# Layer 1 attention: the softmax weights turned by 32x32 block transposes and an exchange through memory, instead of by TensorE

## The chip, the cores and the metric

One core of a Trainium2 chip runs the whole program. The metric is device time in microseconds: the median of three runs. Each time of a single instruction comes from one profiled execution.

## The reference, cut to what matters

Two layers, each attention and then a feed-forward part, on 8 sequences of 256 tokens with 512 features. The change lies in the attention of layer 1:

```python
H, KV, HD, HID = 32, 8, 128, 512        # 32 query heads, 8 key heads, 128 wide
q, k, v = x @ wq, x @ wk, x @ wv        # q and k are rotated (rope)
scores  = q @ k.T / sqrt(HD)            # causal mask
out     = softmax(scores) @ v           # four query heads share one k and v
y       = out @ wo
```

## The kernel before

The kernel works in fp32 precision by splitting an operand into a high half (fp32r, rounded by a copy) and a low half (the rest, by a subtraction); `product` is three matmuls: high with high, high with low, low with high. TensorE therefore needs both halves of everything it reads.

`attention1` runs 64 steps: 8 groups g (one key head and its four query heads) by 8 sequences b; step n works on n = 8g + b. Each engine has its program written out in order, and semaphores join them. In step n the engines do this:

- TensorE: `scores(n-1)` (two transposes of v at L1515, the fp32 matmuls of the first query tile at L1521, the products of the second), `project(n)` (k, v and the four q), `turn(n-1)` (twelve 128x128 fp32 transposes of the weights p into PSUM, L1533 to L1538), `rows(n-2)` (the output product), `values(n-1)` (weights by v).
- ScalarE: `outputs(n-2)` (high half of the attention output, L1628), `softmax(n-1)` (high half of V at L1635, eight exponentials at L1640), `projected` (v out of PSUM, L1646), `keys` (high half of k, L1650), `queries` (L1654), `turned(n-1)` (high half of the turned weights, L1661).
- VectorE: `scored(n-1)` (low half of the outputs L1712, low half of V L1722, eight masked reductions L1734), `keys(n)` (rotation, L47 to L49), `normalised(n-1)` (four `tensor_scalar` of 128x128 and four of 128x256 in place in SBUF, L1745), `queries(n, 0)` and `queries(n, 1)` (rotations, L47 to L49), `turned(n-1)` (three subtractions PSUM minus SBUF, L1767), `accumulate(n-2)` (L1773).
- GpSimd: the sum that ends the rotation of k (L1848), the low half of k (L1850), then for each pair of query heads the sum (L1453) and the low half (L1455).

TensorE's `scores(n)` waits for the last of GpSimd's low halves (q_lo 2n+2). `queries` of GpSimd waits for VectorE's rotation, and its two halves are separated by a copy of ScalarE.

Weights are loaded once per group. Between the last step of a group and the first of the next, ScalarE makes four high halves (`split_qkv`, L1605), GpSimd and VectorE make the low halves (L1447); two steps later `split_wo` does the same for the output weights. In the last group VectorE also computes layer norm statistics (L1784 to L1790) and the scaling (L1797), which waits for GpSimd's power (L1878).

The SyncE queue issues all DMAs. In `attention1` before, it carries two weight loads per group.

Of the kernel before, what the change touches and what calls it, by code (L numbers as in the profile page):

```python
# [1379 lines left out]
def attention1(nc, x2, x2T_hi, x2T_lo, w_attn, w_ffn, b2_row, cos, sin, mask, ident, stage, early, rows_t, raw1, b2, Y, x2T_stored, Wk, Wv, Wq, bank, turned_q, turned_k, vT, weights, handed, mhalf, begun):  # L1380
# [6 lines left out]
    with ExitStack() as ctx:  # L1387
# [14 lines left out]
        V = tuple(turned_q[:, i * S:(i + 1) * S].rearrange("p (t d) -> p t d", t=TT) for i in range(2))  # L1402
        p = rows_t[:, HG * S:HG * S + 3 * HG * P].rearrange("p (h t) -> p h t", h=HG)
        pT = pair("pT", [P, 3 * HG * P])
        o = turned_q[:, 2 * S:6 * S].rearrange("p (h t) -> p h t", h=HG), sb("o_lo", [P, HG, S], F32R)
# [5 lines left out]
        ffn_in, xt_in = sem("ffn_in"), {b: sem(f"xt_in{b}") for b in (2, 3)}  # L1411
        y_in, raw_in = sem("y_in"), sem("raw_in")
# [44 lines left out]
        @block.sync  # L1457
        def _(sp):
            for b in range(2, B):
# [5 lines left out]
                if b == 2:  # L1465
                    sp.dma_start(Y[:], x2).then_inc(y_in, 16)
            sp.dma_start(raw1[:], w_ffn[:, 0, 0:raw1.shape[1]]).then_inc(ffn_in, 16)
            sp.dma_start(b2[:], b2_row.partition_broadcast(P)).then_inc(ffn_in, 16)
            with sp.Fori(1, G) as g:
                sp.wait_ge(wo_lo, g)  # L1470
                sp.dma_start(raw, wa[:, g, 0:KV + QO]).then_inc(raw_in, 16)
                sp.wait_ge(wkv_lo, g)
                sp.wait_ge(wq0_lo, g)
                sp.wait_ge(wq1_lo, g)
                sp.dma_start(raw[:, 0:QO], wa[:, g, KV + QO:]).then_inc(raw_in, 16)
            sp.wait_ge(ffn_in, 32)

        @block.tensor
        def _(pe):
            def project(n, b, g):  # L1480
# [20 lines left out]
                for h in range(HG):  # L1501
                    if h % 2 == 0 and (not isinstance(n, int) or n >= 2):
                        pe.wait_ge(o_lo, 2 * n - 3 + h // 2)
                    for kt in range(KT):
                        mm = product(pe, bank[:, Q0 + h // 2, h % 2 * S:(h % 2 + 1) * S],
                                     halves(Wq, slice(None), kt, slice(h * HD, (h + 1) * HD)), xT(kt),
                                     kt == 0, kt == KT - 1)
                    if h % 2:
                        mm.then_inc(q_done, 1)

            def scores(m):
# [7 lines left out]
                pe.wait_ge(pT_lo, 3 * m)  # L1519
# [34 lines left out]
            def values(m, last=False):  # L1554
                pe.wait_ge(v_lo, m + 1)
                for i in range(2):
                    pe.wait_ge(pT_lo, 3 * m + 1 + i)
                    if not last:
                        pe.wait_ge(q_parts, 2 * m + 3 + i)
                    product(pe, bank[:, Q0 + i, :], halves(V, slice(None), 0), halves(pT, slice(None), slice(i * 512, i * 512 + 512)),  # L1560
                            True, False)
                pe.wait_ge(pT_lo, 3 * m + 3)
                for i in range(2):
                    out = bank[:, Q0 + i, :].rearrange("p (h s) -> p h s", h=2)[:, :, P:S]
                    x = halves(pT, slice(None), slice(1024 + i * 256, 1024 + i * 256 + 256))
                    x = tuple(a.rearrange("p (h s) -> p h s", h=2) for a in x)
                    mm = product(pe, out, halves(V, slice(None), 1), x, False, True)
                    mm.then_inc(o_done, 1)

            def step(n, b, g, g_rows):  # L1570
# [8 lines left out]
            step(1, 1, 0, 0)  # L1579
            pe.wait_ge(xt_in[2], 32)  # L1580
            step(2, 2, 0, 0)
            pe.wait_ge(xt_in[3], 32 * (B - 3))
            with pe.Fori(3, B) as b:
                step(b, b, 0, 0)
            with pe.Fori(1, G) as g:
                step(g * B, 0, g, g - 1)
                step(g * B + 1, 1, g, g - 1)
                with pe.Fori(2, B) as b:
                    step(g * B + b, b, g, g)
# [13 lines left out]
        def _(act):  # L1603
# [27 lines left out]
            def softmax(m):  # L1631
                act.wait_ge(v_turned, m + 1)
                if not (isinstance(m, int) and m == 0):
                    act.wait_ge(o_done, 2 * m)
                act.activation(V[0], bank[:, KVB, 0:S].rearrange("p (t d) -> p t d", t=TT), ACT.Copy).then_inc(v_hi, 1)  # L1635
# [20 lines left out]
            def turned(m):  # L1656
                for i in range(3):
                    act.wait_ge(p_turned, 3 * m + 1 + i)
                    if i == 0 and not (isinstance(m, int) and m == 0):
                        act.wait_ge(o_done, 2 * m)  # L1660
                    act.activation(pT[0][:, i * D:(i + 1) * D], bank[:, S0 + i, :], ACT.Copy).then_inc(pT_hi, 1)  # L1661

            def step(n):
                if not isinstance(n, int) or n >= 2:
                    outputs(n - 2)
                softmax(n - 1)
                projected(n)
                keys(n)
                if isinstance(n, int) and n == 1:
                    turned(n - 1)  # L1670
                    queries(n, 0)
                else:
                    queries(n, 0)
                    turned(n - 1)
                queries(n, 1)

            step(1)
            split_wo(0, first=True)
            step(2)
            with act.Fori(3, B) as b:  # L1680
                step(b)
            with act.Fori(1, G) as g:
                split_qkv(g)
                step(g * B)
                step(g * B + 1)
                split_wo(g)
                with act.Fori(2, B) as b:
                    step(g * B + b)
            outputs(STEPS - 2)
            softmax(STEPS - 1)  # L1690
            act.wait_ge(ffn_in, 32)
# [4 lines left out]
            turned(STEPS - 1)  # L1696
# [6 lines left out]
        def _(dve):  # L1703
# [11 lines left out]
            def scored(m, outputs_of=None):  # L1715
# [6 lines left out]
                dve.tensor_tensor(V[1], bank[:, KVB, 0:S].rearrange("p (t d) -> p t d", t=TT),  # L1722
                                  V[0].bitcast(F32), ALU.subtract).then_inc(v_lo, 1)
# [39 lines left out]
            def turned(m):  # L1763
                for i in range(3):
                    dve.wait_ge(pT_hi, 3 * m + 1 + i)
# [33 lines left out]
            def step(n, b_rows, split=None, complete=None):  # L1799
                scored(n - 1, None if isinstance(n, int) and n < 2 else n - 2)  # L1800
# [6 lines left out]
                turned(n - 1)  # L1807
                if not isinstance(n, int) or n >= 2:
                    accumulate(n - 2, b_rows)
# [3 lines left out]
            step(1, None)  # L1813
            dve.wait_ge(y_in, 16)
            with dve.Fori(2, B - 1) as b:
                step(b, b - 2)
            step(B - 1, B - 3, split=1)
            with dve.Fori(1, G - 1) as g:
                step(g * B, B - 2)
                step(g * B + 1, B - 1)  # L1820
                with dve.Fori(2, B - 1) as b:
                    step(g * B + b, b - 2)
                step(g * B + B - 1, B - 3, split=g + 1)
            step((G - 1) * B, B - 2)
            step((G - 1) * B + 1, B - 1)
            step((G - 1) * B + 2, 0)
            with dve.Fori(3, B) as b:
                step((G - 1) * B + b, b - 2, complete=b - 3)
                normalise(b - 3)
            scored(STEPS - 1, STEPS - 2)  # L1830
            normalised(STEPS - 1)
            statistics(B - 3)
            turned(STEPS - 1)
            accumulate(STEPS - 2, B - 2)
# [10 lines left out]
        def _(pool):  # L1845
            def step(n):
# [3 lines left out]
                pool.tensor_tensor(k[1], k32, k[0].bitcast(F32), ALU.subtract).then_inc(k_lo, 1)  # L1850
                for i in range(2):
# [14 lines left out]
            def group(g):  # L1866
# [3 lines left out]
                step(g * B + 1)  # L1870
                split_wo(g)
                with pool.Fori(2, B) as b:
# [13 lines left out]
            step((G - 1) * B + 1)  # L1886
            split_wo(G - 1)
            step((G - 1) * B + 2)
            pool.wait_ge(mhalf_set, 1)
            with pool.Fori(3, B) as b:  # L1890
                step((G - 1) * B + b)
                rescale(b - 3)
# [348 lines left out]
def two_layers(nc, ins, out):  # L2241
# [4 lines left out]
    with ExitStack() as ctx:  # L2246
        def sb(name, shape, dt=F32):
# [22 lines left out]
        Y, raw1, b2 = sb("Y", [P, NT, D]), sb("raw1", [P, 2 * KT * P + 2]), sb("b2", [P, D])  # L2270
        attention1(nc, x2.rearrange("p b t d -> p (b t) d"), x2T_hi, x2T_lo, ins["w_attn1"], ins["w_ffn1"], ins["b2"],
                   cos1, sin1, mask, ident, stage, early, rows, raw1, b2, Y, x2T_stored, Wk1, Wv1, Wq1, bank, turned_q, turned_k, vT1, weights, handed, mhalf, begun)
# [75 lines left out]
```

## Time and profile before

| what | value |
|---|---|
| median of 3 runs | 2186.04 us (2185.71 to 2186.43) |
| the profiled execution's own time | 2187.78 us |
| its span in the trace | 2186.0 us |
| granted TensorE clock, mean | 0.991 |
| busy in the span: TensorE, VectorE, ScalarE, GpSimd | 97%, 69%, 49%, 34% |
| steps 1 to 63 of `attention1` | about 541 to 1795 us |

The span is the part of an execution between the first and the last instruction; the 1.8 us between it and the execution's own time lie around it. A busy share is a mean over three different stages (layer 0, attention 1, feed-forward 1).

### The profile page before, as it was taken

To read this page: it belongs to the slowest core of one execution; us is meant where nothing else is said; L and a number is where in the kernel's file an instruction comes from. 1 tells how busy PE (TensorE), PEld (TensorE's weight loads), DVE (VectorE), ACT (ScalarE), POOL (GpSimd) and SP (SyncE) were. 2 spreads that over 40 slices of the span, in tenths; PEclk is the share of its full clock that TensorE was granted. 3 is DMA by queue.
4 is the path that set the end of the run, shared out by engine and by line. 5 is a ranking of instruction groups with operands and counts; after the bars stand their busy time and mean duration, and the time that the engine had idled before them with its cause. 6 is when DMAs were issued, how large, how long until landed. Compare 5 with 4: busy or idle time off the path is not lost. (4 is left out here: it accounts for less than half of the span.)

```text
span 2186.0 us, 45039 instructions
## 1 busy us (share of the span) xinstructions
PE 2129.5 (97%) x14656; PEld 1868.8 (85%) x14656; DVE 1502.5 (69%) x4832; ACT 1067.4 (49%) x2791; POOL 739.6 (34%) x656
## 2 busy tenths in 40 slices
PE   7899999998999999999999999999999999999998
PEld 5677777766899999999999999999999997888886
DVE  5466666665777778777777777778787895333336
ACT  6888887883444434444445345444444443222222
POOL 5454454422323333324324324234233235110011
PEclk9999999999999999999999999999999999999999
DMA  2121101123500000000000001001000000100002
GB/s 92 40 69 49 48 10 38 39 78 114 229 0 20 30 0 19 29 0 19 29 0 19 29 0 47 1 0 48 0 0 19 0 0 30 30 22 26 19 19 77
DMA packets 19833, 73.06 MB, mean 33 GB/s; under 512 B 2624, under 2 KB 3136, under 8 KB 17600
## 3 DMA queue, kind: packets, MB, share of 16 engines
q1 hardware_dynamic: 19776, 72.36, 9.3%
q8 instruction: 28, 0.46, 0.1%
q14 instruction: 29, 0.24, 0.0%
HBM read 55.57 MB, written 16.78 MB: 33 GB/s over the span
## 5 line engine op out<-in xcount | busy, mean ns | idle before, releaser
L1640 ACT ACTIVATE kept_rows<-kept_rows,a_nmax 128x128 f32<-128x128 f32 (+1 forms) x512 | 227.4, 446 | 63.1 <-DVE a_nmax L1734 61.9
L986 DVE CUSTOM_DVE_ANT_0 kept_weights<-bank,kept_mask 128x256 f32<-128x256 f32 (+1 forms) x512 | 152.1, 353 | 126.7 <-issue 79.5
L1654 ACT ACTIVATE kept_turned_q<-kept_rows 128x256 fp32r<-128x256 f32 x126 | 52.8, 419 | 362.7 <-POOL kept_rows L1453 362.7
L1453 POOL TENSOR_TENSOR kept_rows<-kept_rows,kept_weights 128x512 f32<-128x512 f32 x126 | 163.6, 1298 | 190.4 <-DVE kept_weights L49 190.4
L1848 POOL TENSOR_TENSOR kept_weights<-kept_weights 128x256 f32<-128x256 f32 x63 | 46.6, 740 | 511.3 <-DVE kept_weights L49 511.3
L26 PE MATMUL bank<-a_XT_hi,kept_Wq_lo 128*128 (+1 forms) x768 | 214.4, 279 | 0.0
L25 PE MATMUL bank<-a_XT_lo,kept_Wq_hi 128*128 (+1 forms) x768 | 214.4, 279 | 0.0
L24 PE MATMUL bank<-a_XT_hi,kept_Wq_hi 128*128 (+1 forms) x768 | 214.4, 279 | 0.0
L24 PE MATMUL bank<-a_Wo_hi,kept_turned_q 128*128 128x512 f32 x512 | 206.8, 404 | 0.0
L25 PE MATMUL bank<-a_Wo_lo,kept_turned_q 128*128 128x512 f32 x512 | 201.2, 393 | 0.0
L26 PE MATMUL bank<-a_Wo_hi,a_o_lo 128*128 128x512 f32 x512 | 200.5, 392 | 0.0
L757 ACT ACTIVATE kept_weights<-kept_weights,l_nmax 128x256 f32<-128x256 f32 (+1 forms) x512 | 191.2, 454 | 10.0 <-DVE l_nmax L986 9.4
L1745 DVE TENSOR_SCALAR kept_rows<-kept_rows,a_rinv 128x128 f32<-128x128 f32 (+1 forms) x512 | 169.7, 392 | 4.5
L1712 DVE TENSOR_TENSOR a_o_lo<-bank,kept_turned_q 128x512 fp32r<-128x512 f32 x128 | 88.4, 691 | 94.0 <-ACT kept_turned_q L1628 82.6
L1734 DVE CUSTOM_DVE_ANT_0 kept_rows<-bank,kept_mask 128x128 f32<-128x128 f32 (+1 forms) x512 | 151.1, 352 | 0.0
L24 PEld LDWEIGHTS bank<-a_XT_hi,kept_Wq_hi 128*128 128x128 f32 x768 | 144.3, 188 | 0.0
L25 PEld LDWEIGHTS bank<-a_XT_lo,kept_Wq_hi 128*128 128x128 f32 x768 | 144.3, 188 | 0.0
L26 PEld LDWEIGHTS bank<-a_XT_hi,kept_Wq_lo 128*128 128x128 f32 x768 | 144.3, 188 | 0.0
L1628 ACT ACTIVATE kept_turned_q<-bank 128x512 fp32r<-128x512 f32 x128 | 69.1, 590 | 126.2 <-PE bank L26 126.2
L1767 DVE TENSOR_TENSOR a_pT_lo<-bank,a_pT_hi 128x512 fp32r<-128x512 f32 x192 | 120.7, 685 | 12.8 <-ACT a_pT_hi L1661 12.7
L24 PE MATMUL bank<-kept_turned_q 128*128 128x256 f32 (+1 forms) x384 | 128.2, 334 | 0.0
L26 PE MATMUL bank<-kept_turned_q 128*128 128x256 f32 (+1 forms) x384 | 122.1, 318 | 0.0
(352 smaller groups left out, 6612.9 us busy)
## 6 DMA issues: line engine op xcount, KB each, us to landing
kept_stage<-w_attn SPq DMA_DIRECT2D x7, 1536.0 KB, 6.1
kept_stage<-w_attn SPq DMA_DIRECT2D x8, 1024.0 KB, 4.8
kept_raw<-w_ffn SPq DMA_DIRECT2D x8, 513.0 KB, 3.5
kept_rows<-xT SPq DMA_DIRECT2D x8, 512.0 KB, 5.7
l_X<-x SPq DMA_DIRECT2D x8, 512.0 KB, 3.9
x<-l_X SPq DMA_DIRECT2D x16, 256.0 KB, 2.0
x2T_hi<-kept_stage SPq DMA_DIRECT2D x8, 512.0 KB, 4.3
x2T_lo<-kept_stage SPq DMA_DIRECT2D x8, 512.0 KB, 5.2
```

The lines of the kernel that those rows point to most:

```text
L24: pe.matmul(out, w[0], x[0], start=first, stop=False)
L25: pe.matmul(out, w[0], x[1], start=False, stop=False)
L26: return pe.matmul(out, w[1], x[0], start=False, stop=last)
L757: act.activation(t, t, ACT.Exp, bias=nmax[:, st, j:j + 1], scale=-1.0).then_inc(exp_done, 1)
L986: dve.tensor_tensor_reduce(t, src, msk, -SCALE, BIG, ALU.add, ALU.min, nmax[:, st, j:j + 1]).then_inc(masked, 1)
L1453: eng.tensor_tensor(q32[:, hs, :], q32[:, hs, :], tmp[:, hs, :], ALU.add).then_inc(q_rot, 1)
L1628: act.activation(o[0][:, 2 * i:2 * i + 2, :], bank[:, Q0 + i, :].rearrange("p (h s) -> p h s", h=2), ACT.Copy).then_inc(o_hi, 1)
L1640: act.activation(t, t, ACT.Exp, bias=nmax[:, j:j + 1], scale=-1.0, accum_out=rsum[:, j:j + 1]).then_inc(exp_done, 1)
L1712: dve.tensor_tensor(dst, bank[:, Q0 + i, :].rearrange("p (h s) -> p h s", h=2), o[0][:, 2 * i:2 * i + 2, :].bitcast(F32), ALU.subtract).th ...
L1734: dve.tensor_tensor_reduce(t, src, msk, -SCALE, BIG, ALU.add, ALU.min, nmax[:, j:j + 1]).then_inc(masked, 1)
L1745: dve.tensor_scalar(t, t, rinv[:, half * HG + h:half * HG + h + 1], None, ALU.mult).then_inc(p_ready, 1)
L1767: dve.tensor_tensor(pT[1][:, c], bank[:, S0 + i, :], pT[0][:, c].bitcast(F32), ALU.subtract).then_inc(pT_lo, 1)
```

## The change

The twelve TensorE transposes of a step go (except in the last step, 63). In their place VectorE transposes each 32x32 block of the weights inside SBUF (three `transpose` of 128x512), one DMA of 768 KB writes them to a buffer in memory, and four DMAs of 192 KB bring them back with the blocks exchanged, in runs of 1536 bytes. ScalarE makes the high half from SBUF (`blocks_high`), GpSimd the low half (`blocks_low`: three subtractions with two SBUF inputs of 128x512), placed between the low half of k and the query rotations. The product with v moves a step later: `values(n-2)` instead of `values(n-1)`, and with it `rows(n-3)`, `outputs(n-3)`, `accumulate(n-3)`. V gets a second buffer. `split_wo` moves a step later. The loads for the feed-forward part go behind the last exchange.

```diff
         @block.sync
+            def blocks_out(m):
+                sp.wait_ge(p_turned, 3 * m + 3)
+                if m > 0:
+                    sp.wait_ge(pT_in, 64 * m)
+                sp.dma_start(p_blocks, blocks).then_inc(p_out, 16)
+            def blocks_in(m):
+                sp.wait_ge(p_out, 16 * m + 16)
+                if m > 0:
+                    sp.wait_ge(o_done, 2 * m)
+                for i in range(P // BL):
+                    dst = pT[1][i * BL:(i + 1) * BL, :].bitcast(F32).rearrange("p (a r) -> p a r", a=P // BL)
+                    sp.dma_start(dst, p_lines[i]).then_inc(pT_in, 16)
+            for m in range(STEPS - 1):
+                blocks_out(m)
+                blocks_in(m)
+                if m % B == 2 and m // B + 1 < G:
+                    load_qkv(m // B + 1)
+                if m % B == B - 1:
+                    load_wo(m // B + 1)
         @block.tensor
             def scores(m):
-                pe.wait_ge(pT_lo, 3 * m)
+                pe.wait_ge(masked, 8 * m)
             def step(n, b, g, g_rows, odd):
                 scores(n - 1)
                 project(n, b, g)
-                turn(n - 1)
-                rows(n - 2, g_rows)
-                values(n - 1)
+                rows(n - 3, g_rows)
+                values(n - 2, odd)
...
             scores(STEPS - 1)
+            rows(STEPS - 3, G - 1)
+            values(STEPS - 2, 0)
+            turn(STEPS - 1)
             rows(STEPS - 2, G - 1)
-            turn(STEPS - 1)
-            values(STEPS - 1, last=True)
+            values(STEPS - 1, 1, by_block=False)
         @block.scalar
+            def blocks_high(m):
+                act.wait_ge(pT_in, 64 * m + 64)
+                act.wait_ge(o_done, 2 * m)
+                for i in range(3):
+                    c = slice(4 * i, 4 * i + 4)
+                    act.activation(pT_by_block[0][:, c], pT_by_block[1][:, c].bitcast(F32), ACT.Copy).then_inc(pT_hi, 1)
             def step(n, odd):
-                outputs(n - 2)
-                softmax(n - 1)
+                outputs(n - 3)
+                softmax(n - 1, 1 - odd)
                 projected(n)
                 keys(n)
+                blocks_high(n - 2)
                 queries(n, 0)
-                turned(n - 1)
                 queries(n, 1)
         @block.vector
+            def blocks_turned(m):
+                dve.wait_ge(p_ready, 8 * m + 8)
+                dve.wait_ge(p_out, 16 * m)
+                for c, keys_of in ((slice(0, 8, 2), slice(2 * P, 3 * P)), (slice(1, 8, 2), slice(0, P)), (slice(8, 12), slice(P, 2 * P))):
+                    dve.transpose(p_sent[:, c], p[:, :, keys_of].rearrange("p h (s q) -> p h s q", q=BL)).then_inc(p_turned, 1)
             def step(n, odd, b_rows, split=None, complete=None):
                 scored, keys, normalised, queries 0, queries 1
+                blocks_turned(n - 1)
                 statistics(complete)
-                turned(n - 1)
-                accumulate(n - 2, b_rows)
+                accumulate(n - 3, b_rows)
         @block.gpsimd
+            def blocks_low(m):
+                for i in range(3):
+                    pool.wait_ge(pT_hi, 3 * m + 1 + i)
+                    c = slice(4 * i, 4 * i + 4)
+                    t = pT_by_block[1][:, c]
+                    pool.tensor_tensor(t, t.bitcast(F32), pT_by_block[0][:, c].bitcast(F32), ALU.subtract).then_inc(pT_lo, 1)
             def step(n):
                 sum and low half of k
+                blocks_low(n - 2)
                 for i in range(2):
                     rotate_queries(pool, n, i)
```

## Rows read from the trace of the kernel before

**Rows 1.** Stretches: span, busy us of PE, PEld, DVE, ACT, POOL, granted clock, DMA.
```profile
1000.00:1200.00 200.00, 200.00 (x1430) 187.35 (x1429) 156.78 (x441) 88.20 (x271) 70.88 (x67) 1.00 0.05 18
```
**Rows 2.** Line L1722, once a step: min/median/max ns, first and last start.
```profile
L1722 DVE TENSOR_TENSOR kept_turned_q<-bank,kept_turned_q x64: 424/425/426, 540.8 to 1795.1; 128x256 fp32r<-128x256 f32 x64
```
**Rows 3.** TensorE's timeline of one step: start us, length us, what.
```profile
1017.80 0.38 PE L1515 MATMUL bank<-kept_ident,kept_vT 128*128 128x128 f32 x2
...
1028.86 0.27 PE L1533 MATMUL bank<-kept_ident,kept_rows 128*128 128x128 f32 x1
...
1030.09 0.48 PE L24 MATMUL bank<-a_Wo_hi,kept_turned_q 128*128 128x512 f32 x1
1030.41 0.39 PE L25 MATMUL bank<-a_Wo_lo,kept_turned_q 128*128 128x512 f32 x1
...
1037.79 0.38 PE L1515 MATMUL bank<-kept_ident,kept_vT 128*128 128x128 f32 x2
```
**Rows 4.** VectorE's timeline of the same step.
```profile
1019.12 0.42 DVE L1722 TENSOR_TENSOR kept_turned_q<-bank,kept_turned_q 128x256 fp32r<-128x256 f32 x1
...
1020.54 0.69 DVE L1712 TENSOR_TENSOR a_o_lo<-bank,kept_turned_q 128x512 fp32r<-128x512 f32 x1 [0.17 <-PE bank L26]
...
1027.07 1.42 DVE L1745 TENSOR_SCALAR kept_rows<-kept_rows,a_rinv 128x256 f32<-128x256 f32 x4
1028.40 0.68 DVE L47 TENSOR_TENSOR kept_rows<-bank,kept_cos 128x512 f32<-128x512 f32 x1
...
1032.83 1.89 DVE L1767 TENSOR_TENSOR a_pT_lo<-bank,a_pT_hi 128x512 fp32r<-128x512 f32 x3 [0.22 <-ACT a_pT_hi L1661]
```
**Rows 5.** ScalarE's timeline of the same step: the high half of k.
```profile
1026.30 0.42 ACT L1650 ACTIVATE kept_turned_q<-kept_weights 128x256 fp32r<-128x256 f32 x1 [2.34 <-POOL kept_weights L1848]
```
**Rows 6.** GpSimd's timeline of the same step.
```profile
1026.80 0.74 POOL L1850 TENSOR_TENSOR kept_turned_q<-kept_weights,kept_turned_q 128x256 fp32r<-128x256 f32 x1 [0.53 <-ACT kept_turned_q L1650]
1030.56 1.30 POOL L1453 TENSOR_TENSOR kept_rows<-kept_rows,kept_weights 128x512 f32<-128x512 f32 x1 [3.02 <-DVE kept_weights L49]
...
1034.91 0.74 POOL L1455 TENSOR_TENSOR kept_turned_q<-kept_rows,kept_turned_q 128x256 fp32r<-128x256 f32 x1 [0.53 <-ACT kept_turned_q L1654]
```
**Rows 7.** VectorE: one `tensor_scalar` beside GpSimd, and the last step's four, alone.
```profile
1007.36 0.62 DVE L1745 TENSOR_SCALAR kept_rows<-kept_rows,a_rinv 128x256 f32<-128x256 f32 x1
1799.83 1.14 DVE L1745 TENSOR_SCALAR kept_rows<-kept_rows,a_rinv 128x256 f32<-128x256 f32 x4
```
**Rows 8.** Feed-forward part: GpSimd pair alone, GpSimd pair and VectorE pair together.
```profile
1822.79 2.52 POOL L2217 TENSOR_TENSOR kept_Y<-kept_Y,kept_b 128x512 f32<-128x512 f32 x2
1824.02 3.00 POOL L2217 TENSOR_TENSOR kept_Y<-kept_Y,kept_b 128x512 f32<-128x512 f32 x2
1824.35 3.21 DVE L2147 TENSOR_TENSOR kept_turned_q<-f_h,kept_turned_q 128x512 fp32r<-128x512 f32 x2 [0.22 <-ACT kept_turned_q L2067]
```
**Rows 9.** Lines L2147 and L2217: min/median/max ns.
```profile
L2147 DVE TENSOR_TENSOR kept_turned_q<-f_h,kept_turned_q x32: 683/692/1782, 1824.3 to 2158.3; 128x512 fp32r<-128x512 f32 x32
L2217 POOL TENSOR_TENSOR kept_Y<-kept_Y,kept_b x16: 1272/1295/2278, 1821.6 to 1855.1; 128x512 f32<-128x512 f32 x16
```
**Rows 10.** ScalarE at a group's start (step begins at 997.81) and two steps later.
```profile
995.27 0.64 ACT L1605 ACTIVATE kept_Wk_hi<-kept_stage 128x512 fp32r<-128x512 f32 x1 [0.21 <-issue]
998.25 1.05 ACT L1628 ACTIVATE kept_turned_q<-bank 128x512 fp32r<-128x512 f32 x2
1035.96 1.92 ACT L1605 ACTIVATE a_Wo_hi<-kept_stage 128x2048 fp32r<-128x2048 f32 x1 [1.13 <-PE bank L26]
```
**Rows 11.** DMA issues: KB each, median us from issue to landing.
```profile
x2T_lo<-kept_stage SPq DMA_DIRECT2D x8, 512.0 KB, 5.2
kept_stage<-w_attn SPq DMA_DIRECT2D x8, 1024.0 KB, 4.8
```
**Rows 12.** TensorE: start of the last `scores`, and the last product of `attention1`.
```profile
1793.69 0.38 PE L1515 MATMUL bank<-kept_ident,kept_vT 128*128 128x128 f32 x2
1813.08 0.40 PE L26 MATMUL bank<-a_Wo_hi,a_o_lo 128*128 128x512 f32 x1
```

More of the change, by code:

```diff
@@ L1552, in rows, with values @@
                     mm.then_inc(y_done, 1)
-            def values(m, last=False):
+            def values(m, slot, by_block=True):
+                v = V[slot]
                 pe.wait_ge(v_lo, m + 1)
@@ L1557, in values @@
                     pe.wait_ge(pT_lo, 3 * m + 1 + i)
[L1558 to L1561, printed above, removed]
+                    if not isinstance(m, int) or m < STEPS - 2:
+                        pe.wait_ge(q_parts, 2 * m + 5 + i)
+                    if by_block:
+                        x = tuple(t[:, 4 * i:4 * i + 4] for t in pT_by_block)
+                        out = bank[:, Q0 + i, :].rearrange("p (c a q) -> p c a q", c=4, q=BL)
+                    else:
+                        x = halves(pT, slice(None), slice(i * 512, i * 512 + 512))
+                        out = bank[:, Q0 + i, :]
+                    product(pe, out, halves(v, slice(None), 0), x, True, False)
                 pe.wait_ge(pT_lo, 3 * m + 3)
@@ L1695, in _ @@
             ins.then_inc(w1_hi, 1)
-            turned(STEPS - 1)
             outputs(STEPS - 1)
@@ L1827, in _ @@
[L1827 to L1830, printed above, removed]
-            normalised(STEPS - 1)
+            step(1, 1, None)
+            dve.wait_ge(xt_in[2], 48)
+            step(2, 0, None)
+            step(3, 1, 0)
+            step(4, 0, 1)
+            step(5, 1, 2)
+            step(6, 0, 3)
+            step(7, 1, 4, split=1)
+            with dve.Fori(1, G - 1) as g:
+                step(g * B, 0, B - 3)
+                step(g * B + 1, 1, B - 2)
+                step(g * B + 2, 0, B - 1)
+                step(g * B + 3, 1, 0)
+                step(g * B + 4, 0, 1)
+                step(g * B + 5, 1, 2)
+                step(g * B + 6, 0, 3)
+                step(g * B + 7, 1, 4, split=g + 1)
@@ new lines, in _ @@
+            step((G - 1) * B, 0, B - 3)
+            step((G - 1) * B + 1, 1, B - 2)
+            step((G - 1) * B + 2, 0, B - 1)
+            step((G - 1) * B + 3, 1, 0)
+            for b in range(4, B):
+                step((G - 1) * B + b, b % 2, b - 3, complete=b - 4)
+                normalise(b - 4)
+            scored(STEPS - 1, 1, STEPS - 3)
+            normalised(STEPS - 1)
+            accumulate(STEPS - 3, B - 3)
+            outputs(STEPS - 2, 0)
+            outputs(STEPS - 2, 1)
@@ L1870, in group @@
                 step(g * B + 1)
+                if not isinstance(g, int):
+                    step(g * B + 2)
                 split_wo(g)
-                with pool.Fori(2, B) as b:
+                with pool.Fori(2 if isinstance(g, int) else 3, B) as b:
                     step(g * B + b)
@@ L1886, in _ @@
             step((G - 1) * B + 1)
+            step((G - 1) * B + 2)
             split_wo(G - 1)
-            step((G - 1) * B + 2)
+            step((G - 1) * B + 3)
             pool.wait_ge(mhalf_set, 1)
-            with pool.Fori(3, B) as b:
+            with pool.Fori(4, B) as b:
                 step((G - 1) * B + b)
-                rescale(b - 3)
+                rescale(b - 4)
+            blocks_low(STEPS - 2)
+            rescale(B - 4)
             rescale(B - 3)
```

179 lines of the change are left out of this document (97 added, 82 removed).

## Prediction, written before the result

> **What bounds the kernel now.** I read the page's slices first, then the busy times by stretch, then the timelines of one step, engine by engine. In the steps of `attention1` TensorE is busy all the time, at the full clock (1.00, the 2.4 GHz level), and VectorE 78% [rows 1]. L1722 runs once a step: (1795.1 - 540.8) / 63 = 19.91 us a step [rows 2]. So a step is as long as TensorE's work, and a microsecond taken from it is gained only as long as the chain through the other engines ends in time. The chain I call positions of is that of the step that starts at 1017.80; a position is the time since then. v and q come from TensorE, ScalarE finishes the exponentials, VectorE rotates k, GpSimd and ScalarE make its halves (the low half of k runs from 9.00 to 9.74), VectorE's `normalised` runs from 9.27, the q rotation from 10.60, GpSimd takes it up at 12.76 and its last q_lo ends at 17.85 [rows 4 to 6]. `scores` of the next step needs that at 19.99 + 0.2 [rows 3]: 2.3 us of slack.
>
> **What is removed.** The twelve transposes take from 1028.86 to 1030.09, 1.23 us, and the product behind them is followed after 0.32 us, where two products of 512 columns otherwise stand 0.23 apart (0.09 more) [rows 3]. So TensorE's step is 19.91 - 1.32 = 18.59 us. Over 62 steps that is 82 us, if nothing takes TensorE's place. The strided operand of `values` I cost at nothing: it has runs of 32 elements and no row shows a price; at a tenth of its 2.1 us it would be 0.2 us a step (13 us in all). I keep that for the range.
>
> **What is added, and whether it is hidden.**
> VectorE: three transposes for three subtractions of 0.60 each (1.89 us for three that overlap, so (1.89 - 0.69) / 2 = 0.60 apart) [rows 4]. The trace has no block transpose. Nearest below is a `tensor_scalar` of 256 columns, 0.27 apart ((1.14 - 0.34) / 3) [rows 7]; nearest above, twice the subtraction, 1.2. I take 0.60: same columns, one input.
> ScalarE: three copies from SBUF for three from PSUM. Rows of 512 columns from SBUF take 0.64 [rows 10], so this is even.
> DMA: 768 KB out, then in. 512 KB out took 5.2 us beside another, 1024 KB in took 4.8 [rows 11]; four issues add about 1 us. I take 9 us, with 6.5 and 13 as bounds. The blocks leave at about position 16.7 (19.7 below), ScalarE wants them at 8.9 of the next step (end of its copy of k, [rows 5]). In steps of 20.6 us that leaves 20.6 - 19.7 + 8.9 = 9.8 us: hidden, by a little. The weight loads queue behind the exchange on SyncE and are needed many microseconds later.
> GpSimd: three more subtractions of two SBUF inputs with 512 columns. Two of that form take 2.52 us, 1.24 apart [rows 8], so 3.7 us. They are written behind the low half of k (9.74), in a gap that ends at 12.76 [rows 6]: alone they would end at 13.5, and q_lo at 13.5 + (17.85 - 12.76) = 18.6. That is still in time for 18.6 + 0.2.
>
> But they aren't alone. VectorE's `tensor_scalar` of 256 columns took 0.62 beside GpSimd's low half of k, four of them 1.14 alone and 1.42 with one GpSimd operation beside [rows 4, 7]: the first stood until GpSimd let go. In the feed-forward part two GpSimd subtractions took 3.00 instead of 2.52 and two VectorE operations 3.21 instead of 1.3, by turns [rows 8, 9]. So three `tensor_scalar`s are left when `blocks_low` begins at 9.70, and each stands behind one whole GpSimd operation: GpSimd starts at 9.7, 11.0 and 12.3 and lets go at about 13.4; the last of the four then runs, and the q rotation starts at 13.6 instead of 10.60, 3.0 us late. GpSimd's rotation starts at 15.76, q_lo ends at 17.85 + 3.0 = 20.85, and the step is 20.85 - 0.2 = 20.6 us. TensorE would idle 2 us of it. Against 19.91 this costs 0.7 x 62 = 44 us. The Trainium skill ("SBUF — State Buffer", section "SBUF: two separate sides") says the same: the port pair that VectorE and GpSimd share is an exclusive lock, held for the whole instruction, by a VectorE operation in a 2-port mode or with two SBUF inputs. By that rule the three GpSimd operations block; it speaks against this change, and what it gives is the sum above. The page on VectorE ("VectorE: DVE Perf Modes", section "The three transpose paths") gives 311 ns for a 128x128 bf16 block transpose; scaled by four, an estimate, 1.2 us for 512 columns; that would be the rival on VectorE below.
>
> **Moved work.** (a) At a group's start ScalarE makes four high halves, 995.27 to 998.34, before the outputs [rows 10]. Before, they fell into the time in which TensorE still had work. Now they start when the chain has just ended (20.85 less the 0.74 of q_lo and a gap: 20.1), so end at 23.1; the outputs and V (1.45 us) put V_hi at 24.6, position 4.0 of the next step, VectorE's L1722 there instead of at 1.32. About 0.25 of it is absorbed by the wait ahead of the second output half. 2.4 us x 7 groups = 17. (b) `split_wo`, 1.92 us [rows 10], in the same way: 20.1 + 1.9 + 1.45 = 23.4, position 2.8, so 1.2 us x 7 = 9. (c) In the last group VectorE's scaling waits for GpSimd's power, behind q_lo: about 1 us in four steps, 4 us. (d) The ends. One `rows` and one `values` move from the first steps to the tail. At the front that gains nothing, since those steps are as long as the chain (1 us at most). At the tail everything before is 19.6 us (1793.69 to 1813.3) [rows 12]; now: `scores` and `rows` 8.2; low halves of step 62 by 12.0 (blocks in at 7.6, a copy, three subtractions), values 12.8, turn 14.1, outputs split 14.3, rows 19.9, values 22.0, transposes of Y 23.7, rows 29.3. That is 9.7 more.
>
> **The sum.** -1 + 44 + 17 + 9 + 4 + 10 = +83 on the span of 2186.0, that is 2269; the profiled execution's own time, 2187.8, is 1.8 above its span and the median of runs, 2186.04, equals the span, so 2269 for the median too.
>
> **Rivals.**
> 1. GpSimd and VectorE don't disturb each other here, or the blocks come so late that they miss `normalised`. TensorE stays the bound at 18.6: -1.31 x 62 = -81, with the 39 of moved work: 2144. For it: L2217's median is 1295 with VectorE busy beside it [rows 9] (but there mostly with PSUM operands). Against: rows 7 and 8. It decides when a step is shorter than 19.91 - 39 / 62 = 19.3. Chance 0.15.
> 2. GpSimd stands aside until all four `tensor_scalar`s are done (L2217's longest, 2278, waited for two operations in a row [rows 9]): it starts at 10.6, ends at 14.4, q_lo at 19.5, step 19.3: -38 + 39 = 2187. Chance 0.17.
> 3. The exchange is late. If the blocks land after `normalised` (D above some 12 us), GpSimd starts behind them and the step is 13.0 + D/2: with D = 14, 20.0 us: +6 + 39 = 2231. Chance 0.12.
> 4. VectorE is the bound: transposes at 1.2 us. Its step then ends at 13.6 + 4.2 (rotations) + 3.6 + 1.2 (sums) + 0.6 (output) = 23.2, where L1722 wants 20.6 + 1.3: step about 21.7, +112 + 15 = 2313. GpSimd stretched further by the turns gives 21.2 and 2305. Chance 0.12.
> 5. My forecast, the turns: 2269, its own range 2245 to 2290. Chance 0.44.
>
> **The numbers.** Range 2180 to 2312: rivals 2, 3, 5 and most of 4; it leaves out rival 1 and the tail of 4, under 2 in 10. A change of 0.2%, 4.4 us, is what the runs could tell from none. Faster by more: rival 1 and a part of 2, 0.21. Within: rest of 2, 0.11. Slower: 0.68.
>
> **What would show it.** In the changed trace: no L1533 lines but in the last step; TensorE's idle time ahead of the fp32 matmuls of `scores`, released by GpSimd's q_lo, about 2 us a step; `tensor_scalar`s with a maximum of over 1 us; L1722 20.6 us apart, and some 2.4 us more at each group's start. It is wrong if the `tensor_scalar`s keep their 0.42, if the idle ahead of `scores` is small or is released by a DMA, or if the transposes take over 0.7.

## The result, and the profile after

| | before | after |
|---|---|---|
| median of the runs, us | 2186.23 (2185.71 to 2188.8, 4 runs) | 2310.19 (2308.45 to 2316.02, 4 runs) |
| the profiled execution's own time, us | 2187.78 | 2311.45 |
| its span, us | 2186.0 | 2309.7 |
| mean granted clock | 0.991 | 0.985 |

The changed kernel is slower: ratio 1.0569, 95% interval 1.0548 to 1.059, or 124 us. The forecast was 2269 us, in a range of 2180 to 2312. The sign and the mechanism were right. The size came out 41 us higher, 2 us inside the range's upper end, and above the 2245 to 2290 that I gave my own forecast alone.

I read the page's head first: busy time and share of each engine, then the busy tenths of VectorE, GpSimd and TensorE in 40 slices.

```profile
PE 2097.7 (91%) x13900; PEld 1793.9 (78%) x13900; DVE 1680.1 (73%) x4832; ACT 1067.5 (46%) x2791; POOL 979.7 (42%) x845
...
PE   6999999987798998898898898889889888999998
...
DVE  4566666666688888888888888888888896433336
...
POOL 5554444333445544454454454454454542311011
```

TensorE's row has 8s in the stretch that belongs to `attention1`, where before it was busy all the time. The same stretch as in [rows 1] shows how much:

```profile
1000.00:1200.00 200.00, 179.69 (x1231) 162.47 (x1230) 171.69 (x405) 81.47 (x252) 97.55 (x88) 1.00 0.29 87
```

TensorE stands idle for 20 of 200 us, at the full clock. VectorE went from 157 to 172 us busy and GpSimd from 71 to 98. L1722 is L1781 now; its first and last start give (1905.3 - 540.9) / 63 = 21.66 us a step on average, after 19.91 [rows 2]:

```profile
L1781 DVE TENSOR_TENSOR kept_turned_q<-bank,kept_turned_q x64: 408/425/426, 540.9 to 1905.3; 128x256 fp32r<-128x256 f32 x64
```

One step shows the cause; it is the last of a group, so only its end differs from the ordinary one before it (997.28 to 1018.23, 20.94 us). First VectorE (the lines answer to [rows 4]; L1745 is L1804, the transposes are L1828):

```profile
1018.23 0.43 DVE L1781 TENSOR_TENSOR kept_turned_q<-bank,kept_turned_q 128x256 fp32r<-128x256 f32 x1 [0.64 <-PE bank L1552]
...
1024.80 1.24 DVE L1804 TENSOR_SCALAR kept_rows<-kept_rows,a_rinv 128x128 f32<-128x128 f32 x4
...
1026.16 4.53 DVE L1804 TENSOR_SCALAR kept_rows<-kept_rows,a_rinv 128x256 f32<-128x256 f32 x4
1030.61 0.68 DVE L47 TENSOR_TENSOR kept_rows<-bank,kept_cos 128x512 f32<-128x512 f32 x1
...
1034.85 1.90 DVE L1828 STREAM_TRANSPOSE kept_ffn_first<-kept_rows 128x512 f32<-128x512 f32 x3
```

Then GpSimd in the same step (to [rows 6]; L1936 is the low half of k, L1930 the low halves of the blocks, L1461 q_lo):

```profile
1025.90 0.75 POOL L1936 TENSOR_TENSOR kept_turned_q<-kept_weights,kept_turned_q 128x256 fp32r<-128x256 f32 x1 [0.53 <-ACT kept_turned_q L1698]
1026.61 3.93 POOL L1930 TENSOR_TENSOR a_pT_lo<-a_pT_lo,a_pT_hi 128x512 fp32r<-128x512 f32 x3
1032.77 1.30 POOL L1459 TENSOR_TENSOR kept_rows<-kept_rows,kept_weights 128x512 f32<-128x512 f32 x1 [2.23 <-DVE kept_weights L49]
...
1037.11 0.73 POOL L1461 TENSOR_TENSOR kept_turned_q<-kept_rows,kept_turned_q 128x256 fp32r<-128x256 f32 x1 [0.53 <-ACT kept_turned_q L1702]
```

And TensorE at the end of that step (to [rows 3]): the `scores` wait for q_lo.

```profile
1037.97 1.15 PE L1552 MATMUL bank<-kept_weights,kept_rows 128*128 128x128 f32 x8 [1.18 <-POOL kept_turned_q L1461]
```

The four `tensor_scalar`s of 256 columns took 1.42 us; they take 4.53, while GpSimd makes its three low halves. GpSimd pays little: its three take 3.93 us, after 3.7 estimated alone. The q rotation follows 3.1 us late and q_lo ends 19.61 us after L1781 (1037.84 - 1018.23), where it ended 16.53 after L1722 before (1035.65 - 1019.12) [rows 4, 6]. Here a group's start follows, and the next L1781 is at 1043.31. In the ordinary steps of the same trace q_lo ends 19.58 to 19.62 us after L1781 too, the next L1781 comes 1.33 us behind it, and the step is 20.93 us.

The exchange is hidden in such a step. SyncE's queue shows the blocks in and the next blocks out:

```profile
1019.10 1.73 SPq L1479 DMA_DIRECT2D a_pT_lo<-p_blocks  x4
1036.77 0.34 SPq L1470 DMA_DIRECT2D p_blocks<-kept_ffn_first  x1
```

and the page's list of DMA issues the size and the median time to landing:

```profile
p_blocks<-kept_ffn_first SPq DMA_DIRECT2D x63, 768.0 KB, 3.2
a_pT_lo<-p_blocks SPq DMA_DIRECT2D x252, 192.0 KB, 3.7
```

The blocks that this step takes in left at 1015.84, and the last of the four parts landed at 1024.58: 8.7 us, where I took 9. ScalarE comes to them at 1025.72. Hidden, by 1.1 us.

Last, the waits of all engines from 620 to 1720 us (engine, line and what it waited for: us in total, times, longest us):

```profile
PE bank L1552 <- POOL kept_turned_q L1461: 59.7, 51, 1.2
...
PE bank L24 <- DVE kept_weights L49: 32.6, 50, 1.0
```

The first is the wait I had forecast. The second is a product of `values`, which waits for the q rotation to leave the banks that it writes: TensorE's 1.8 us of idle time a step is split over two places, but both are the same lateness.

The 123.7 us by stretches, from the times between one L1781 (L1722) and the next:

| stretch | forecast | measured |
|---|---|---|
| steps 1 and 2 | -1 | +10.3 |
| ordinary lengthening of the later steps | +44 (0.7 in each of 62) | +60 (57 steps, 1.06 each) |
| what is more at 7 group starts and `split_wo` | +26 (3.7 each) | +29 (4.1 each) |
| the last four steps (1.06 each is 4.2 of it) | +4 | +10.5 |
| behind the last L1781 | +10 | +13.4 |

Three of the 29 us are the clock's. At five of the seven group starts TensorE waits 3.0 to 3.3 us for L1781, the low half of V; behind three of these waits the granted clock falls, and the step takes 21.7 us instead of 20.7. The same 4 us of such a step, in a group where it fell and in the next one, where it did not (column eight is the clock):

```profile
870.10:874.10 4.00, 3.44 (x20) 3.47 (x21) 3.23 (x19) 3.35 (x15) 1.07 (x1) 0.70 0.37 72
1043.30:1047.30 4.00, 3.43 (x29) 3.46 (x30) 3.24 (x19) 3.33 (x15) 0.96 (x1) 1.00 0.37 85
```

### The profile page after: what moved, and what is told of

It reads as the page before. It is cut to its first block and busy times, and to the rows that moved or that the text cites. A ratio compares the mean times of both kernels' runs of the same rounds, so it can differ in the third digit from the quotient of the medians.

```text
span 2309.7 us, 43393 instructions
## 1 busy us (share of the span) xinstructions
PE 2097.7 (91%) x13900; PEld 1793.9 (78%) x13900; DVE 1680.1 (73%) x4832; ACT 1067.5 (46%) x2791; POOL 979.7 (42%) x845
## 3 DMA queue, kind: packets, MB, share of 16 engines
q1 hardware_dynamic: 65136, 171.47, 23.6%
## 5 line engine op out<-in xcount | busy, mean ns | idle before, releaser
L1804 DVE TENSOR_SCALAR kept_rows<-kept_rows,a_rinv 128x128 f32<-128x128 f32 (+1 forms) x512 | 358.5, 759 | 4.5
L1930 POOL TENSOR_TENSOR a_pT_lo<-a_pT_lo,a_pT_hi 128x512 fp32r<-128x512 f32 x189 | 247.7, 1337 | 19.6 <-ACT a_pT_hi L1710 19.6
L24 PE MATMUL bank<-a_Wo_hi,kept_turned_q 128*128 128x512 f32 x512 | 201.9, 394 | 1.1 <-DVE a_o_lo L1771 1.1
L1552 PE MATMUL bank<-kept_weights,kept_rows 128*128 128x128 f32 x504 | 73.4, 289 | 74.1 <-POOL kept_turned_q L1461 70.2
L24 PE MATMUL bank<-a_pT_hi,kept_turned_q 128*128 128x512 f32 (+1 forms) x256 | 94.7, 370 | 50.7 <-DVE kept_weights L49 38.1
L1552 PEld LDWEIGHTS bank<-kept_weights,kept_rows 128*128 128x128 f32 x504 | 61.8, 193 | 88.7 <-issue 88.7
L24 PE MATMUL bank<-kept_turned_q 128*128 128x256 f32 (+1 forms) x384 | 129.0, 336 | 0.0
```

The source lines that it names most:

```text
L24: pe.matmul(out, w[0], x[0], start=first, stop=False)
L1552: mm = pe.matmul(bank[:, SQ0, h * P:(h + 1) * P], q32[:, h, 0:P], k32[:, 0:P], start=True, stop=True)
L1804: dve.tensor_scalar(t, t, rinv[:, half * HG + h:half * HG + h + 1], None, ALU.mult).then_inc(p_ready, 1)
L1930: pool.tensor_tensor(t, t.bitcast(F32), pT_by_block[0][:, c].bitcast(F32), ALU.subtract).then_inc(pT_lo, 1)
```

## The experiments

All ratios are against runs of the kernel before on the same chip (2187.2 us in the first four experiments, 2187.5 in the last four). "Step" is the time between two L1781 (L1722) in the middle of a group.

**1. GpSimd's low halves out.**

```diff
-pool.tensor_tensor(t, t.bitcast(F32), pT_by_block[0][:, c].bitcast(F32), ALU.subtract).then_inc(pT_lo, 1)
+hi = pT_by_block[0][:, c]
+pool.tensor_tensor(t[:, 0, 0, 0:16], t[:, 0, 0, 0:16].bitcast(F32), hi[:, 0, 0, 0:16].bitcast(F32), ALU.subtract).then_inc(pT_lo, 1)
```

> The changed kernel, with GpSimd's three low halves of the blocks cut from 128x512 to 128x16 each (the rest of the low half is left out, so this part of the product is not computed). Everything else stays: the block transposes, the exchange through memory, ScalarE's high halves, the order on every engine. Theory (GpSimd's low halves and VectorE's four 128x256 scalings take turns at SBUF): the scalings fall from 4.5 us together to about 1.4, the query rotation and q_lo come 3.1 us earlier, TensorE becomes the bound, the ordinary step falls from 20.93 us to 18.6 to 18.9, and the whole to about 2180 us (2165 to 2195). Rival A (the exchange lands late and sets the step): the step stays at 20.9, the whole at 2305 to 2310. Rival B (TensorE pays for the block-wise operand): step 20.9, whole 2305 to 2310.

Measured: 2153.01 us, ratio 0.9843 (0.9823 to 0.9863). The step is 18.60 us. VectorE's four scalings in one of them, and two of GpSimd's three small operations:

```profile
1014.96 1.42 DVE L1804 TENSOR_SCALAR kept_rows<-kept_rows,a_rinv 128x256 f32<-128x256 f32 x4
...
1015.41 0.56 POOL L1931 TENSOR_TENSOR a_pT_lo<-a_pT_lo,a_pT_hi 128x16 fp32r<-128x16 f32 x2
```

The scalings are back at 1.42 us and the step is the 18.59 that I had worked out for TensorE without `turn`. Exchange, block transposes, one-step delay and the block-wise operand of `values` were all still there. So rivals A and B fall, and 157 us hang on three GpSimd operations. The total is 27 us below what I expected, and below my range. Part of it is the step, at the lowest of the 18.6 to 18.9 that I gave; and I had not counted that the steps at group starts and in the last group lose more than an ordinary one (3.1 instead of 2.3 us: 21.8 after 24.9, 19.31 after 22.42).

**2. The four scalings on ScalarE.** GpSimd's low halves stay whole.

```diff
 # VectorE, normalised: only the half with 128 columns is left
-t = p[:, h, 0:2 * P] if half else p[:, h, 2 * P:3 * P]
+if half: continue
+t = p[:, h, 2 * P:3 * P]
 # ScalarE, behind blocks_high and ahead of queries
+act.wait_ge(rinv_done, 2 * m + 2)
+for h in range(HG):
+    t = p[:, h, 0:2 * P]
+    act.activation(t, t, ACT.Copy, scale=rinv[:, HG + h:HG + h + 1]).then_inc(p_ready, 1)
```

> The changed kernel, with the four 128x256 scalings of each step moved from VectorE to ScalarE, behind its high halves of the blocks; GpSimd's three low halves stay whole and in their place. Theory (turn-taking at SBUF): nothing of VectorE runs beside the low halves any more, so the query rotation starts on time; GpSimd's query sums then stand about 1.1 us late behind the low halves, q_lo ends 17.6 us after V_lo instead of 19.6, step about 18.9 to 19.2, whole about 2190 us (2178 to 2202). Rival C (GpSimd's own queue is simply 3 us longer, and the scalings beside it do not matter): the step stays at 20.9 and the whole within 10 us of 2310. Rivals A and B as in the first run: 2305 to 2310.

Measured: 2186.89 us, ratio 0.9999 (0.9989 to 1.0009). From the timelines of one step, first ScalarE's four scalings:

```profile
1069.68 1.70 ACT L1716 ACTIVATE kept_rows<-kept_rows,a_rinv 128x256 f32<-128x256 f32 x4
```

then GpSimd's three low halves and its first query sum:

```profile
1068.99 3.80 POOL L1940 TENSOR_TENSOR a_pT_lo<-a_pT_lo,a_pT_hi 128x512 fp32r<-128x512 f32 x3
1072.74 1.30 POOL L1459 TENSOR_TENSOR kept_rows<-kept_rows,kept_weights 128x512 f32<-128x512 f32 x1
```

and the query rotation of VectorE beside them:

```profile
1068.71 0.69 DVE L47 TENSOR_TENSOR kept_rows<-bank,kept_cos 128x512 f32<-128x512 f32 x1 [0.20 <-DVE a_rinv L1808]
1069.42 0.69 DVE L48 TENSOR_TENSOR kept_weights<-bank,kept_sin 64x512 f32<-64x512 f32 x1
```

GpSimd does the same work in the same place, the rotation beside it (one input in PSUM) keeps its 0.69 us, and the step is 18.60. So it isn't GpSimd's longer queue (rival C): it is the pair of VectorE's all-SBUF scaling and GpSimd. My 18.9 to 19.2 for the step was too high: VectorE reaches its rotation earlier than in the kernel before, and GpSimd's sums, right behind the low halves, end in time. The whole met its 2190 since what the steps gave more, the group starts took: they are 24.9 us, and the trace shows a wait there that the changed kernel has hardly (1.0 us in all), up to 2.8 us of ScalarE's at each of 6 group starts (16.0 us in all):

```profile
1154.21 0.63 ACT L1653 ACTIVATE kept_Wk_hi<-kept_stage 128x512 fp32r<-128x512 f32 x1 [2.84 <-issue]
```

**3. The kernel before, with three GpSimd subtractions behind the low half of k.** Nothing of the change.

```diff
 pool.tensor_tensor(k[1], k32, k[0].bitcast(F32), ALU.subtract).then_inc(k_lo, 1)
+for t in (raw1[:, 0:D], raw1[:, D:2 * D], b2[:]):
+    pool.tensor_tensor(t, t, t, ALU.subtract)
```

> The kernel before, with three GpSimd subtractions 128x512 of SBUF tiles (fp32) behind the low half of k in the 56 steps of groups 1 to 7, and nothing else of the change: no exchange, no block transposes, no new order. (They write over the first weights of the feed-forward part, so its result is not computed rightly.) Theory (turn-taking): the four 128x256 scalings beside them go from 1.42 us to about 4.5; here the turn of the weights on TensorE waits for them, some 2.8 us in each of the 56 steps, so the step goes from 19.87 to about 22.5 and the whole to about 2335 us (2310 to 2345). Rival C (only GpSimd's queue grows, by 3.0 us, and the slack before q_lo sets the step is 2.2): scalings stay at 1.42, step 19.9 to 20.7, whole 2186 to 2232.

Measured: 2379.5 us, ratio 1.0878 (1.0857 to 1.09). Most of the steps are 23.6 to 23.8 us, some 22.15. VectorE in one of the long ones:

```profile
1271.01 3.76 DVE L1745 TENSOR_SCALAR kept_rows<-kept_rows,a_rinv 128x256 f32<-128x256 f32 x4
```

and GpSimd:

```profile
1271.45 2.14 POOL L1853 TENSOR_TENSOR kept_raw<-kept_raw 128x512 f32<-128x512 f32 x2
1273.54 1.08 POOL L1853 TENSOR_TENSOR kept_b<-kept_b 128x512 f32<-128x512 f32 x1
```

The turn-taking appears in the old kernel too, from GpSimd's work alone: 3.76 us for the four scalings, three of which start 1.05 us apart, one GpSimd operation (shorter here: one tile is both inputs). The price was higher than expected, above my range of 2310 to 2345, and the granted clock says why. Two stretches of a step, behind 1.95 us in which TensorE waited for the scalings:

```profile
1251.20:1254.40 3.20, 3.20 (x14) 3.10 (x15) 3.13 (x5) 0.00 (x0) 1.22 (x1) 0.52 0.00 0
1254.40:1257.40 3.00, 3.00 (x14) 2.39 (x14) 2.78 (x6) 2.28 (x5) 2.04 (x3) 0.94 0.00 0
```

After that wait TensorE ran for some 3 us at 0.52, in effect the 1.2 GHz level. That makes a step of 22.15 one of 23.7: of 3.85 us a step, 2.0 to 2.05 are the wait (95.0 us in 47 waits), 1.6 the clock, and some 0.2 what TensorE loses besides when it starts again.

**4. The first exchange ahead of the large loads.**

```diff
 for b in range(2, B):
     # ... loads of XT[b], and Wo's raw weights for b == 2
-    if b == 2: sp.dma_start(Y[:], x2).then_inc(xt_in[2], 16)
+    if b == 4: blocks_out(0); blocks_in(0)
+sp.wait_ge(xt_in[2], 32)
+sp.dma_start(Y[:], x2).then_inc(xt_in[2], 16)
```

(VectorE waits for Y one step later, TensorE for the input alone.)

> The changed kernel, with the first exchange issued ahead of the start's large loads (blocks 5 to 7 of the input and the 4 MB of Y behind it) instead of behind all of them. Theory (the first exchange stood in the queue behind some 10 MB, and step 2 took 28.9 us for it): step 2 falls to 21 to 22, the whole by 7 us, to about 2303 us (2300 to 2305), ordinary steps unchanged. Rival (those loads are then late themselves, and step 3 waits for them): step 3 grows by what step 2 gives back, whole within 2 us of 2310.

Measured: 2304.14 us, ratio 1.0538 (1.052 to 1.0556). In the changed kernel step 2 had these waits (558 to 592 us):

```profile
ACT a_pT_hi L1710 <- DMA a_pT_lo<-p_blocks: 10.3, 1, 10.3
...
PE bank L24 <- POOL a_pT_lo L1930: 9.8, 1, 9.8
```

They are gone, the first three steps took 63.0 us instead of 72.9, and the last L1781 starts 6.45 us earlier. The forecast total was right by sign and size, its way was not: step 2 fell to 24.0 us and not to 21 to 22, step 3 gave 3.1 us and step 1 gave 1.9. Step 1 has no exchange to wait for; there TensorE no longer waits for Y (7.4 us before), which the moved waits did and not the exchange. The remaining 3.4 us were lost in steps behind group starts. In the changed kernel the clock fell behind three of the five long waits there, and here behind all five, behind two of them for twice as long (21.5 to 21.7 and 22.5 us, instead of 20.7 with the full clock). Why the clock fell in more groups is open.

**5. One of the three low halves out.**

```diff
 hi = pT_by_block[0][:, c]
+if i == 2:
+    t, hi = t[:, 0, 0, 0:16], hi[:, 0, 0, 0:16]
 pool.tensor_tensor(t, t.bitcast(F32), hi.bitcast(F32), ALU.subtract).then_inc(pT_lo, 1)
```

> The changed kernel, with only the last of GpSimd's three low halves cut from 128x512 to 128x16 (that third of the low half is left out). Theory (one scaling of VectorE waits out one operation of GpSimd, about 1.04 us longer each): one of the three slow scalings goes back to its own pace, the step falls from 20.93 us by 1.04 to about 19.9, the whole to about 2245 us (2238 to 2253). Rival (any GpSimd work there costs the same, or the last of the three does not matter): the step stays above 20.5, or falls at once to 18.6 (2153).

Measured: 2253.01 us, ratio 1.0298 (1.0278 to 1.0319). The step is 19.91 us, 1.02 less, and the four scalings take 3.49 us, 1.04 less:

```profile
1005.95 3.49 DVE L1804 TENSOR_SCALAR kept_rows<-kept_rows,a_rinv 128x256 f32<-128x256 f32 x4
```

So each GpSimd operation costs one scaling one turn. The total is 8 us above the middle of what I gave, at the range's upper end. Some 4 us of that lie in two steps behind group starts, where the clock fell here (21.5 us) and not in the changed kernel (20.7), and 2 us in the first three steps, which lost 1.3 us together instead of three times 1.04.

**6. All repairs together.** Experiments 2 and 4, and at a group's start:

```diff
 # ScalarE
-split_qkv(g)            # high halves of Wk, Wv, Wq, then outputs and V
+split_kv(g)             # high halves of Wk, Wv
 outputs(n - 3)
 act.activation(V[slot][0], ...).then_inc(v_hi, 1)
+split_q(g)              # high halves of Wq
 # VectorE: split_wq(g) behind V's low half instead of behind accumulate
```

> The second experiment (four 128x256 scalings on ScalarE) together with the fourth (first exchange ahead of the start's large loads), and at the start of each group ScalarE takes the outputs and the values of the last step between its high halves of Wk, Wv and those of Wq, with VectorE's low half of Wq behind its low half of the values. Theory: 2187 less 6 us for the start, less about 1.7 us in each of 7 group starts, where TensorE waited 5.7 us: about 2169 us (2160 to 2178), with group-start steps of about 23.2 us instead of 24.9. Rival (the group start is set by GpSimd's low halves of Wq, and the reordering gives nothing there): 2181 (2178 to 2184).

Measured: 2164.68 us, ratio 0.9891 (0.9875 to 0.9908): faster than both kernels, by 23 us than the one before. Ordinary steps are 18.60 us, TensorE is busy for 197 of 200 us, and the group starts are 21.7 us:

```profile
1000.00:1200.00 200.00, 196.87 (x1334) 182.02 (x1333) 148.01 (x400) 104.55 (x311) 108.08 (x101) 0.98 0.33 101
```

The group starts gave nearly twice what I forecast (3.2 us instead of 1.7); the step behind them took 0.9 of it back (20.75 on the average instead of 19.85, at a lower clock for a part of it in both kernels). What TensorE waits for there now is GpSimd's low half of Wv (17.9 us at 6 group starts, 680 to 1660 us):

```profile
PE bank L24 <- POOL kept_Wv_lo L1453: 17.9, 6, 3.1
```

**7. The three subtractions of experiment 3, behind the query rotations.**

```diff
 for i in range(2):
     rotate_queries(pool, n, i)
+for t in (raw1[:, 0:D], raw1[:, D:2 * D], b2[:]):
+    pool.tensor_tensor(t, t, t, ALU.subtract)
```

> The kernel before with the same three GpSimd subtractions as in the third experiment, placed behind the two query rotations of the step instead of ahead of them (in 51 steps). There VectorE has no scaling to do beside them, only operations with an input in PSUM. Theory (turn-taking with VectorE's all-SBUF operations): no price but some at the group starts, 2187 us (2185 to 2200), step 19.87. Rival C (GpSimd's longer queue costs wherever it stands): 2200 to 2380.

Measured: 2204.8 us, ratio 1.0078 (1.0058 to 1.0098). Ordinary steps are 19.87 us, as without them, and the 256-column scalings keep 411 ns on the average:

```profile
L1745 DVE TENSOR_SCALAR kept_rows<-kept_rows,a_rinv 128x256 f32<-128x256 f32 x200 | 70.6, 411 | 1.8
```

In the ordinary step the price is that of the place, not of the work: 3.8 us ahead of the rotations, nothing behind them. All of the 17.3 us lie in six steps behind group starts (21.6 or 23.1 us instead of 19.45). There the subtractions stand ahead of GpSimd's low halves of the new weights, and TensorE waits for Wv's (11.1 us in 6 groups, 1.85 each). In the three steps of 23.1 the granted clock fell behind that wait (0.51 from 844.0 to 847.4 in the first); that is 4.6 us more. This is the part of rival C that holds, and 5 us more than I had allowed for it: the total alone lies in rival C's range, and it is the ordinary step that speaks against it.

**8. Two subtractions instead of three.**

```diff
-for t in (raw1[:, 0:D], raw1[:, D:2 * D], b2[:]):
+for t in (raw1[:, 0:D], raw1[:, D:2 * D]):
```

> The third experiment with two subtractions instead of three. Theory (each costs one turn of 0.7 to 1.05 us; with three, TensorE stood idle for 1.9 us ahead of the turn of the weights, and the granted clock then fell to half for some 3 us, which made 3.85 us of 1.9): with two the idle is 0.8 to 1.2 us, the clock does not fall, the step goes to 20.7 to 21.1, the whole to 2235 us (2225 to 2255). Rival (no part of the clock's: the price is in proportion to the operations, 2379.5 - 2187 = 192 for three): 2187 + 128 = 2315.

Measured: 2270.45 us, ratio 1.0378 (1.0357 to 1.0399). The step is 21.36 us: TensorE waits 1.27 us ahead of `turn` (60.5 us in 48 waits, 680 to 1700 us), and starting again adds 0.2. The clock behind the wait stays up:

```profile
1247.60:1250.60 3.00, 2.94 (x19) 2.68 (x20) 2.93 (x6) 0.00 (x0) 0.91 (x1) 1.00 0.00 0
```

So the price isn't in proportion: 83 us for two, 192 for three. The third cost 0.79 us a step of its own (22.15 - 21.36) and in most steps the clock's 1.6. The total missed my range (2225 to 2255), and the rival's 2315 too. Both my numbers for the wait and for the step were low by about 0.3 us, since I let a GpSimd operation cost as little as 0.7 us.

## Why the prediction came out as it did

**What is removed: right.** TensorE's step without `turn` is 18.60 us (experiments 1, 2 and 6), forecast 18.59. An ordinary step before was 19.87 and not the average of 19.91, so 18.55 is the number to compare with: the strided operand of `values`, costed at nothing, costs at most 0.05 us a step, not the 0.2 of its bound.

**What is added: right in mechanism and nearly in size.** The block transposes take 0.60 us each (three in 1.90), as taken, and the 1.2 that I named as an estimate from the Trainium skill's figure ("VectorE: DVE Perf Modes", section "The three transpose paths", bf16) did not come true. ScalarE's three copies take 1.66 us, the exchange 8.7 instead of 9. The decisive term was that each `tensor_scalar` stands behind one whole GpSimd operation and the rotation starts 3.0 us late: it starts 3.1 late. Experiment 5 gives the price of one operation (1.04 us), experiments 2 and 7 that both partners are needed, experiment 3 that nothing else of the change is. By the rule that the Trainium skill states ("SBUF — State Buffer", section "SBUF: two separate sides"), the port pair that VectorE (in a 2-port mode or with two SBUF inputs) and GpSimd share belongs to whichever of the two starts first, for the whole instruction. By that rule the traces agree: 4.53 us for the scalings beside GpSimd and 1.42 with one operation beside them. That the two then change places after every single instruction is what the runs show beyond it.

**The step: mis-sized by 0.3 us.** I let `scores` run on without a break once q_lo was there, 20.85 - 0.2 = 20.65, which I rounded to 20.6. The runs show that a stopped TensorE loses some 0.2 us more before it is back in step: q_lo was 0.08 later than forecast, and L1781 came 1.33 us after the end of q_lo instead of 1.12 (1.32 - 0.2). Of these 0.21 us, 0.11 lie between the end of q_lo and the first fp32 product, which I had at 0.02 and which came at 0.13, and the rest in the eight products themselves, 1.15 us in the changed kernel (the L1552 line above) against 1.06 before:

```profile
1018.02 1.06 PE L1521 MATMUL bank<-kept_weights,kept_rows 128*128 128x128 f32 x8
```

Over 57 steps the missing 0.3 us are 17 us, the largest part of the 41; the start's 11 come next.

**The start: wrong.** I wrote "At the front that gains nothing, since those steps are as long as the chain (1 us at most)". I had counted no DMA of the moved steps: the first exchange was issued at 558.9, behind some 10 MB of loads on the same queue, which a kernel without an exchange doesn't mind, and landed 16.5 us later. Step 2 took 28.9 us. Experiment 4 shows it: with the exchange ahead of the loads and the waits for Y moved, the first three steps took 9.9 us less, 8.0 of them in steps 2 and 3. How much of that is the queue's and how much the moved waits' was not separated.

**Group starts: right in size, the cause in part shown.** 4.1 us each instead of 3.7, and the difference is the 3 us of the clock, which I had not counted. That ScalarE's order matters there is shown in experiment 6: outputs and V ahead of Wq's high halves, with VectorE's low half of Wq moved too, gave 3.2 us each. It was tried together with the scalings on ScalarE, not in the changed kernel alone.

**The last group: the mechanism was missed.** The forecast let VectorE's scaling of the output wait for GpSimd's power, 1 us each. In the trace VectorE is busy nearly throughout (74.4 of 80 us from 1820 to 1900): with 3.1 us lost to the turns and 2.6 us more of statistics and scaling, the chain goes through it all the way from one L1781 to the next, but for 1.4 us in which it waits for v, at 22.42 us a step. Where the scalings are free the same steps take 19.31 us (experiment 1).

**The tail: 13.4 instead of 9.7.** The wait for the last blocks' low halves came as forecast (2.3 us). The wait for the first product of the feed-forward part grew from 2.05 to 3.45 us (3.1 to 3.4 in experiments 1, 2, 4 and 5, 2.1 in experiment 6); where the other 2 us are I have not shown.

**The rivals.** By the total alone rival 4 (2305 to 2313) came nearer to 2310 than my own forecast; what decides against it is the transposes' 0.60 us and the ordinary step of 20.93, which TensorE's wait for q_lo ends. Its own sum has a slip besides: a step that ends at 23.2 where L1722 wants 1.3 is 21.9 long and not 21.7, 12 us more in all. That the total fell inside my range is in part luck: the step, the start and the last group were all too short, and the range ends 2 us above the result. Rival 1, no disturbance, is what experiment 1 looks like (2153; it gave 2144). Rival 2, GpSimd stands aside until the scalings are done, didn't happen: the two alternate from the first operation on. Rivals 3 and 4 (a late exchange, VectorE the bound) hold for step 2 and for the last four steps alone.

## What to carry to other kernels

Before a GpSimd operation is put into a gap, look at what VectorE does in that very gap: an all-SBUF `tensor_scalar` beside it waited for a whole GpSimd operation each, and the same work was free beside VectorE operations that read PSUM. A transfer that is new in a kernel has to be followed through the queue it joins at the start too, behind the loads that were harmless there. When a step is set by a chain and not by TensorE, its idle time has a further price: some 0.2 us for starting again each time, and with waits of 1.85 us and more, in some steps, the clock.

## What the hardware showed that I had not expected

- The alternation is strict and one-sided. Of four scalings the first takes 0.64 us, as it did before beside the low half of k (0.62, and 0.35 alone), and the next three take 1.38, 1.37 and 1.38 us, each the length of one GpSimd operation. GpSimd's three take 1.34 us each against 1.29 in experiment 2. So VectorE waits by turns for another's whole instruction, and GpSimd loses 0.05 us a turn, less than the 0.27 by which scalings alone stand apart; why so little, no run shows.
- Behind some waits of TensorE the granted clock fell to half for some 3 us, and the length of the wait alone does not decide it. With waits of 1.27 us it never fell (experiment 8). With 2.05 us it fell in most steps of experiment 3 and in some not (those took 22.15 us instead of 23.7); with 1.85 us it fell in three of six steps of experiment 7, and with 3.0 to 3.3 us in three of five of the changed kernel.
- With the scalings on ScalarE, ScalarE stood still for up to 2.8 us at the start of each group without waiting for anything that the trace shows, and one of the two queues that carry instructions (q14) moved 64 packets between 640 and 1640 us, after 38 in the changed kernel and 4 before. That longer unrolled code is fetched again at each loop's turn would fit. No experiment was made on it.
